# Gathers that skip the slots a piece does not own, over rows zeroed by GpSimd

## What was changed

The index of a slot that the piece does not own becomes -1, which, read as an unsigned number, lies over the bound that each gather now has; such an index moves no row. GpSimd therefore sets all of x_slot to zero at the start of each feed-forward. The extra row of x_rows, and the DMA that filled it, are gone. The list of semaphores of the softmax attention loses one that nothing used, and one for the zeroing is added.

```diff
@@ attention_a, SyncE @@
-            sp.wait_ge(first_here, 16)
-            sp.dma_start(c.x_rows[0:1, :], c.ident[0:1, 0:D]).then_inc(later_in, 16)
             sp.wait_ge(routing_here, 16)
-            sp.wait_ge(later_in, 16 * 4)
+            sp.wait_ge(later_in, 16 * 3)
@@ feed_forward @@
-        x_rows = c.x_rows[0:1 + T * P, :]
-        x_table = x_rows[1:, :].rearrange("(p t) d -> p t d", t=T)
+        x_rows = c.x_rows[0:T * P, :]
+        x_table = x_rows.rearrange("(p t) d -> p t d", t=T)
@@ feed_forward, GpSimd @@
                 nc.gpsimd.indirect_dma_start(x_slot[:, j, :], None, x_rows,
-                                             bass.IndirectOffsetOnAxis(ap=x_index[:, j:j + 1].bitcast(U32), axis=0)).then_inc(gathered[j % len(gathered)], 16)
-
+                                             bass.IndirectOffsetOnAxis(ap=x_index[:, j:j + 1].bitcast(U32), axis=0),
+                                             bounds_check=T * P - 1, oob_is_err=False).then_inc(gathered[j % len(gathered)], 16)
+
+            nc.gpsimd.memset(x_slot[:], 0.0).then_inc(c.slots_zeroed, 1)
+            pool.wait_ge(c.slots_zeroed, 1 if first else 2)
             pool.wait_ge(x_stored, 32)
             pool.wait_ge(index_ready, 1)
@@ feed_forward, VectorE @@
-            nc.vector.tensor_copy(x_index[:], p_table[:, 0:PIECES]).then_inc(index_ready, 1)
+            nc.vector.tensor_scalar(x_index[:], p_table[:, 0:PIECES], -1.0, None, ALU.add).then_inc(index_ready, 1)
@@ softmax_attention @@
-        alone_in = [sem(f"alone_in{g}") for g in range(GROUPS)]
+        alone_in = {g: sem(f"alone_in{g}") for g in range(1, GROUPS)}
@@ program @@
-        c.x_rows = nc.dram_tensor("x_rows", (1 + TILES * P, D), F32, kind="Internal").ap()
+        c.slots_zeroed = c.sem("slots_zeroed")
+        c.x_rows = nc.dram_tensor("x_rows", (TILES * P, D), F32, kind="Internal").ap()
```

## What the kernel has to compute

```python
def _L0_ffn_ref(x, Wg, W1, W2, W3):          # D=128, H=352, E=8, TOP_K=2
    xt = x.reshape(B * S, D)
    scores = xt @ Wg.T
    topk_scores, topk_idx = jax.lax.top_k(scores, TOP_K)
    gate = jax.nn.silu(jnp.einsum('td,ehd->teh', xt, W1))
    up = jnp.einsum('td,ehd->teh', xt, W2)
    y = jnp.einsum('teh,edh->ted', gate * up, W3)
    onehot = jax.nn.one_hot(topk_idx, E, dtype=x.dtype)
    w = jnp.einsum('tke,tk->te', onehot, topk_scores)
    out = jnp.einsum('te,ted->td', w, y)
    return out.reshape(B, S, D)
```

## The kernel as it stood

| | |
|---|---|
| time, median of 3 runs | 322.5 us |
| the profiled execution, its own time | 322.66 us |
| its span on the slowest core (core 3) | 320.8 us |
| spans of the 8 cores | 314.0 to 320.8 us |
| granted TensorE clock, by core | 0.984 to 0.989 of full speed |
| TensorE busy | 294.0 us, 92% of the span |
| VectorE, ScalarE, GpSimd busy | 210.3, 184.1, 56.6 us |
| software DMA queue (the gathers) | 1216 packets, 2.49 MB |

### One profiled run, no edit

One profiled execution on the slowest core, in us unless ns is written; L12 is line 12 of the kernel. 1 busy time (PEld: TensorE's weight loads), 2 busy tenths in 40 slices (PEclk: granted clock), 3 DMA queues, 4 the chain that ended last, 5 costly groups with the idle time before them and its releaser, 6 DMA issues. The chain is left out here.

```text
span 320.8 us, 6132 instructions; the slowest of 8 cores (314.0 to 320.8 us)
## 1 busy us (share of the span) xinstructions
PE 294.0 (92%) x2028; PEld 226.7 (71%) x2028; DVE 210.3 (66%) x587; ACT 184.1 (57%) x370; POOL 56.6 (18%) x73
## 2 busy tenths in 40 slices
PE   8588999799999998987999999999999999689994
PEld 3454877799999977544666666666666578579993
DVE  2648996257666656598979787898970256145663
ACT  2118993466545535678477768676768631266651
POOL 0400017345230000027010103000000002643000
PEclk9799999799999999999999999999999999999999
DMA  7991102111110000003000200200000010885000
GB/s 162 312 314 76 37 1 46 38 29 32 27 25 3 0 2 0 0 2 68 0 2 2 65 2 0 53 15 2 1 2 3 0 35 8 38 35 44 2 2 33
DMA packets 4127, 12.17 MB, mean 38 GB/s; under 512 B 1057, under 2 KB 1698, under 8 KB 3842
## 3 DMA queue, kind: packets, MB, share of 16 engines
q1 hardware_dynamic: 2882, 9.30, 10.2%
q0 software_dynamic: 1216, 2.49, 8.1%
HBM read 9.16 MB, written 1.05 MB: 32 GB/s over the span
## 5 line engine op out<-in xcount | busy, mean ns | idle before, releaser
L1226 DVE TENSOR_REDUCE s_row_max<-s_bank 128x1 f32<-128x512 f32 x128 | 80.6, 683 | 14.0 <-PE s_bank L1356 13.9
L1165 ACT ACTIVATE s_prob<-s_bank 128x512 f32<-128x512 f32 x128 | 69.0, 608 | 30.4 <-PE s_bank L1384 29.7
L1384 PE MATMUL s_bank<-s_q_st,k_pad 128*128 128x256 f32 x256 | 55.2, 305 | 0.8 <-ACT s_whole L1152 0.6
L1384 PEld LDWEIGHTS s_bank<-s_q_st,k_pad 128*128 128x128 f32 x256 | 42.9, 189 | 18.1 <-ACT s_prob L1165 9.3
L1356 PE MATMUL s_bank<-k_pad,s_q_st 128*128 128x512 f32 x128 | 52.4, 422 | 1.9 <-DVE s_row_max L1226 1.5
L613 POOL DMA_INDIRECT f_x_slot<-x_rows,f_x_index x38 | 37.4, 985 | 77.6 <-DVE f_x_index L745 41.1
L869 PE MATMUL f_bank<-w_high,f_x_parts 128*128 x152 | 39.6, 343 | 0.0
L646 ACT ACTIVATE hid<-f_bank 128x352 f32<-128x352 f32 x38 | 17.6, 462 | 30.9 <-PE f_bank L869 28.3
L1397 PE MATMUL s_bank<-s_prob,v_all 128*32 128x256 f32 x512 | 34.3, 385 | 0.4 <-ACT s_prob L1165 0.4
L152 PE MATMUL f_bank<-pack_first 128*128 128x256 f32 x132 | 33.5, 389 | 1.0 <-issue 1.0
L780 DVE TENSOR_TENSOR hid<-hid,f_bank 128x352 f32<-128x352 f32 x38 | 19.8, 521 | 21.7 <-ACT hid L646 19.9
(11 more groups left out here) (169 smaller groups left out, 383.9 us busy)
## 6 DMA issues: line engine op xcount, KB each, us to landing
w_in<-in_w_in SPq DMA_DIRECT2D x2, 1408.0 KB, 14.2
w_out<-in_w_out SPq DMA_DIRECT2D x2, 768.0 KB
k_pad<-s_k_st SPq DMA_DIRECT2D x12, 128.0 KB, 2.4
pack_b<-in_pack_b SPq DMA_DIRECT2D x1, 777.0 KB
f_x_slot<-x_rows,f_x_index POOLq DMA_INDIRECT x38
x<-in_x SPq DMA_DIRECT2D x2, 256.0 KB, 4.7
x_rows<-both SPq DMA_DIRECT2D x2, 256.0 KB, 3.4
pack_first<-in_pack_first SPq DMA_DIRECT2D x1, 320.0 KB, 3.7
```

Of the source, the lines that this page charges most:

```text
L1165: nc.scalar.activation(prob[n % (2 * GH)][:].rearrange("p a q -> p (a q)"), e_bank(n)[:], ACT.Exp, scale=SCALE).then_inc(exp_done, 1)
L1226: nc.vector.reduce_max(row_max[u % 2][:, t, h, half:half + 1], p_s[n % RING][:], AX_X).then_inc(max_done, 1)
L1384: last = nc.tensor.matmul(e_bank(n)[:, a * UQ:(a + 1) * UQ], k_pad[g % 2][h][:, first:first + P], q_st[g][:, at:at + UQ], start=True, stop ...
```

## On the chip

New time over old: 1.0153, so slower.

The kernel became slower: 327.69 us median of 4 runs (325.24 to 329.61) against 322.61 us before, a ratio of 1.0153 with a 95% interval of 1.011 to 1.0196, about 5 us.

What follows compares the result with a forecast made beforehand. TensorE was taken to bound the kernel, held up by gathers only at a feed-forward's first pieces. Sum: 322.5 - 2.3 (f2) - 0.5 (f1) + 0.2 (bound's work in two issues) = 319.9 us, range 317.3 to 322.8.

Steps and rivals of the forecast that it cites:

- The zeroing: Start of each feed-forward: about 3.2 us in f1 and 2.1 in f2, while GpSimd is idle, before the indices come.
- the strongest way to be slower: Zeroing slows VectorE's normalising and sorting, skipped rows still cost queue places: about 1.5 us lost, 324.0 us; slower 0.14.
- The repeated reads of the spare row: f2's gathers: 47% of slots read one spare row, 30% in f1; taken for what makes f2's packets slow, 0.79 us each.
- The second and third gather of f2: f2's first pieces: should land about 3 us after issue, not 4 to 6, giving back TensorE's 2.2 us of waits at least partly.
- f2 was to gain 2.3 us: f2's first pieces: TensorE's 2.2 us of waits at least in part, plus some of ScalarE's 2.4, put at 2.3 us.
- ScalarE's 2.37 us wait before a Silu: f2, soon after TensorE's waits for the second and third gather: some of it was counted in the 2.3 us gain.
- f1 was to gain 0.5 us: f1's first matmuls: they wait for split weights rather than rows, so 0.5 of their 1.90 us stall is counted.
- The bound's work per issue: Each gather's issue, two of them on the path: perhaps 0.1 us added each.

## Review

### Why the prediction was wrong

The prediction was 319.9 us, faster by 2.6; the kernel took 327.69. The main cause of the measured outcome is the zeroing, not the gathers. GpSimd's zeroing of x_slot runs at the very moment when VectorE normalises the rows that open a feed-forward. It holds VectorE's first normalisation until it is over (2.02 us for 0.34), TensorE runs dry for 1.58 us, and in f1 its granted clock falls to 0.5, the 1.2 GHz level, for 3.4 to 10.2 us. Added alone to the kernel before, the zeroing made it slower by a ratio of 1.017 (1.0095 to 1.0246); given to ScalarE, which does it after the normalisations, with the rest of the change kept, the ratio to before was 0.9993 (0.9941 to 1.0044) where the change as made had 1.0153. On core 7, the slowest of the profiled execution, f1 lost 5.0 us up to its indices and f2 0.9; the time rose by about 5.

The Trainium skill, "SBUF — State Buffer", section "Who interferes with whom", says that VectorE and GpSimd share one pair of SBUF ports, that a `tensor_scalar` can run in a mode that takes both of VectorE's pairs, and that whoever issues first keeps the shared pair for its whole instruction while the other fully blocks. The trace agrees: the zeroing started first, and the hold ended at 29.92 us, within 0.1 us of the zeroing's end at 29.84, and in f2 at 261.74, with the zeroing's end at 261.66. The runs show the hold and when it ends; that the ports are the means is the page's statement and was not tested by itself.

Step by step:

- The zeroing was taken to be free, "while GpSimd is idle and before the indices come". This is the step that failed. Its length was about right (2.55 us in f1 and 1.70 in f2, for 3.2 and 2.1), and GpSimd was idle; but a neighbour was not. From f1's first transposes to its indices the kernel took 14.7 us before (15.6 on one core) and 17.1 to 20.0 after; in f2 8.9 and then 9.8 (11.2 on one core).
- The prediction named, as the strongest way to be slower, that the zeroing slows VectorE, and priced it at about 1.5 us lost; slower by over 0.3% had a chance of 0.14. The mechanism was this one, and VectorE's hold alone is indeed 1.5 us in f1: with filler matmuls on TensorE over the wait, f1's stretch was 16.2 us on every core, with the clock whole. What was not priced is f2's 0.9 us and the clock, the rest of 2.4 to 5.3 us.
- The repeated reads of the spare row, which every unowned slot fetched, were taken for what makes f2's packets slow. A packet fell from 0.79 to 0.08 us when they were gone, which fits. But repetition alone does not explain it: with the zeroing alone added, and the spare row still read, core 5's packets took 0.20 us over the same stretch (22.7% of 16 engines over 17 us, by 312). What else counts is open.
- The second and third gather of f2 were to land about 3 us after issue. TensorE's waits for them (1.61 and 0.59 us) are gone in the profiled core.
- f2 was to gain 2.3 us, part of it from ScalarE's 2.37 us wait before a Silu. On the die that does not set the time a gain of that size came: in the kernel in which ScalarE zeroes, the span of those cores fell by 2.3 us (315.6 to 313.3). On the die that sets the time nothing came (319.2 to 320.3). The step that failed is the reading of that wait as one for rows. Before the change it stood on the die with the less busy queue (1.88 to 3.52 us on cores 0 to 3, 0.10 on cores 4 to 7), and the matmuls that the Silu at 281.82 us waited for are shown to end at 279.84; it remained when the packets' share of the DMA engines fell from 74.1% to 8.1% (3.81 us on core 7), and it vanished when plain loads took the gathers' place in f2: 11.2 us from the first Silu to the seventh on those cores, for 15.5 to 18.7.
- f1 was to gain 0.5 us out of a 1.90 us stall of TensorE: not seen. The row of that stall names VectorE's product `hid`, not rows. On the die with the stalls f1's first seven Silus took 12.9 to 13.3 us after the change, 12.1 to 14.8 before.
- The bound's work per issue is small, as foreseen: 1.00 us for 0.94, where 0.1 us an issue was allowed without a row for it.

What the stalls of the one die are is open. In the trace of the kernel after, core 7's second group of hidden-layer matmuls in f2 is shown at 277.04 to 278.25 us, and the semaphore increment at its end, for which ScalarE's Silu waits, is recorded at 282.74; core 3, on the other die, shows the same increment within 0.03 us of its group's end, and on the cores with stalls about a tenth of the semaphore events is missing from the record (2573 on core 7, 2856 on core 3). So by the record signals come late there while GpSimd's gathers run. Which part of a gather does it, the making of its descriptors or its landings, was not tried, nor whether the recording itself has a part in it.

### What to carry to other kernels

Before giving work to an idle engine, look at what its neighbours do in that stretch and who waits for them: here a fill on GpSimd cost 5 us because a chain ran through VectorE at that moment, and on ScalarE, after that moment, it left the time where it had been. A short hole in TensorE's work can cost more than its length: the 1.58 us here cost up to 3.8 us more in clock, and filler matmuls over the wait kept the clock whole, at no cost seen in f1 and about 0.1 us in f2. And where the cores of one die are slower than those of the other, compare the same wait on both dies before naming its cause, and read a gain from the cores that set the time.

### What the runs showed that was not expected

- One VectorE instruction of 128 columns took 2.02 us for 0.34 beside a zeroing of 2944 columns by GpSimd; the zeroing itself shows no loss (0.87 ns a column, 0.89 for f2's 1920 columns).
- 128-row gathers with 47% of their rows on one spare row kept 16 DMA engines 74.1% busy in a stretch where the same gathers without those rows took 8.1%.
- With indirect gathers from GpSimd, TensorE's signals can be recorded late on one of the two dies (by 4.49 us in the case above): there f2's first Silu to the seventh took 15.5 to 18.7 us with gathers and 11.2 with plain loads of more bytes.
